# Gated node messages: two matrix products per half batch and their gating, against one product per batch with a gated mixing matrix

### What does this kernel compute?

```python
def gnn(h, adj_in, adj_out, ...):              # h = layernorm(x)
    origin = where(adj_in <= 0, adj_in, 1.0)
    h_in = einsum('mn,bnd->bmd', origin * adj_in, h)
    in_gate = einsum('bnd,do->bno', h, gate_weight) + bias_gate
    msg_in = (h_in + edge_bias) * sigmoid(in_gate)
    h_out = einsum('mn,bnd->bmd', origin.T * adj_out, h)
    out_gate = einsum('bnd,do->bno', h, out_gate_weight) + out_bias_gate
    msg_out = (h_out + out_edge_bias) * sigmoid(out_gate)
    msg_loop = h * sigmoid(einsum('bnd,do->bno', h, loop_gate))
    return relu(msg_in + msg_out + msg_loop)
x = x + gnn(layernorm(x), adj, adj, ...)
# ffn, on h = layernorm(x): feat = mean(h, axis=0); w = softmax(feat @ Wr + br, axis=-1)
# each expert e: relu(bn(h @ W1[e] + b1[e])), relu(bn(. @ W2[e] + b2[e])), . @ Wo[e] + bo[e], summed with w
x = x + ffn(layernorm(x), ...)
```

### What does the change do?

The three gated messages of one batch member become one product: for each member a mixing matrix is built, the in-matrix with rows scaled by the in gate, plus the out-matrix by the out gate, plus the identity by the loop gate. TensorE transposes it, ScalarE copies it, and one F32 product per member (256 columns) adds into banks that ScalarE and VectorE have first filled with the gated edge biases. VectorE makes x1 straight from these banks. The matrices of the next slot are built in unit 3; transposes stand in unit 0, the products in unit 1, x1 in unit 2; gate products move from units 2 and 3 to 1 and 2, and `norm2` of a group from unit 3 to unit 1 of the next slot. The first tile of the expert network is transposed from `x2_buf` in place of a copy loaded from DRAM.

```diff
-            t_ring = sba("t_ring", [P, 2, Q, D])
+            x2_buf = sba("x2_buf", [P, Q, D])
+            mix = sba("mix", [P, Q * P])
+            mixT = sba("mixT", [P, Q * P])
             w_raw = sba("w_raw", [P, WRING, WCOLS])
             z1_odd = sba("z1_odd", [P, HW])
-            in_matT = sba("in_matT", [P, P])
-            out_matT = sba("out_matT", [P, P])
-            ident_r = sba("ident_r", [P, P], F32R)
-            edge_hi = sba("edge_hi", [P, 2, D], F32R)
-            edge_lo = sba("edge_lo", [P, 2, D], F32R)
+            in_mat = sba("in_mat", [P, P])
+            out_mat = sba("out_mat", [P, P])
+            edge = sba("edge", [P, 2, D])
             gate_w = sba("gate_w", [P, NG, D])
             gate_b = sba("gate_b", [P, NG])
...
         bank = ctx.enter_context(nc.psum_tensor("bank", [P, 8, 512], F32))
...
+            def load_x2(t):
+                if isinstance(t, int) and t == 1:
                     sp.wait_ge(s_bn, 4)
-                sp.wait_ge(s_x2st[slot], (t // 2 + 1) * 16 if isinstance(t, int) else t * 8 + (16 - slot * 8))
+                sp.wait_ge(s_xT, t * KC)
+                sp.wait_ge(s_x2st, t * 16 + 16)
                 sp.dma_start(x2_in[:].rearrange("p q d -> p (q d)"),
                              x2_dram[bass.ds(t, 1), :, :].rearrange("a n c -> n (a c)")).then_inc(s_x2in, 16)
...
@@ -505,20 +516,17 @@
                 u0 = first_unit(k, j)
                 head = isinstance(s, int) and s < LAG
                 for i in range(4):
-                    if i == 3 and some(s):
-                        if some(s - 2):
-                            pool.wait_ge(s_x2, s - 1)
-                        rsqrt(1, s, mv2[:, j % 2], rstd2[:, j % 2], shift2[:, j % 2])
                     if some(u0 + i):
                         split1_lo(u0 + i, i % 2, (z1, z1_odd)[i % 2])
+                    if i == 3 and some(s):
+                        rsqrt_x1(s, j % 2)
                     if i == 1 and some(s + 2, NQ):
                         if some(s):
 
-                            pool.wait_ge(s_h, s + 1)
+                            pool.wait_ge(s_h, s * 2 + 2)
                         rsqrt(0, s + 2, mv1[:, j % 2], rstd1[:, j % 2], shift1[:, j % 2])
-                    if i == 0 and some(s - 1):
-                        sum_x2(s - 1, j - 1)
+                    if i == 2 and some(s - 1):
+                        sum_x2(s - 1)
                     if head and s >= -1:
...
                     act.wait_ge(s_l1, (t - 1) * (E * KC))
                 nc.scalar.activation(xh[par][:, c * R:(c + 1) * R], bank[:, b, :], ACT.Copy).then_inc(s_xh, 1)
 
-            def gate_in(s, j, p):
-                act.wait_ge(s_msg, s * 2 + p + 1)
-                if p == 0:
-                    act.wait_ge(s_gate, s + 1)
-                    if some(s - 2):
-                        act.wait_ge(s_acc, s)
-                        act.wait_ge(s_x2st[j % 2], (s // 2) * 16 if isinstance(s, int) else s * 8 - 8 * (j % 2))
-                for q in (2 * p, 2 * p + 1):
-                    ins = nc.scalar.activation(t_ring[:, j % 2, q, :], bank[:, 4, (q % 2) * D:(q % 2 + 1) * D],
-                                               ACT.Copy, scale=gates[:, j % 2, q, 0:1])
-                ins.then_inc(s_t1, 1)
+            def mix_in(s, j):
+                act.wait_ge(s_gate, s + 1)
+                if some(s - 1):
+                    act.wait_ge(s_mixT_ps, s)
+                else:
+                    act.wait_ge(s_setup, 3)
+                for q in range(Q):
+                    ins = nc.scalar.activation(mix[:, q * P:(q + 1) * P], in_mat[:], ACT.Copy,
+                                               scale=gates[:, j % 2, q, 0:1])
+                ins.then_inc(s_mix1, 1)
+            def seed_in(s, j):
+                if some(s - 1):
+                    act.wait_ge(s_x1, s)
+                else:
+                    act.wait_ge(s_bits, 1)
+                    act.wait_ge(s_const, 16 * N_CONST)
+                for q in range(Q):
+                    ins = nc.scalar.activation(out_ps[:, q], edge[:, 0, :], ACT.Copy, scale=gates[:, j % 2, q, 0:1])
+                ins.then_inc(s_seed1, 1)
+            def copy_mixT(s):
+                act.wait_ge(s_mixT_ps, s + 1)
+                if some(s - 1):
+                    act.wait_ge(s_msg, s)
+                nc.scalar.activation(mixT[:], bank[:, 7, :], ACT.Copy).then_inc(s_mixT, 1)
 
             def norm1(s, j, half):
 
                 if half == 0:
                     act.wait_ge(s_rs[0], s + 1)
                     if some(s - 2):
-                        act.wait_ge(s_x1, s - 1)
+                        act.wait_ge(s_msg, s - 1)
                 for q in (2 * half, 2 * half + 1):
                     ins = nc.scalar.activation(h_ring[:, j % 2, q, :], x_ring[:, j % RING, q, :], ACT.Identity,
                                                bias=shift1[:, j % 2, q:q + 1], scale=rstd1[:, j % 2, q:q + 1])
-                if half == 1:
-                    ins.then_inc(s_h, 1)
+                ins.then_inc(s_h, 1)
 
             def norm2(s, j):
 
                 act.wait_ge(s_rs[1], s + 1)
+                if some(s - 1):
+                    act.wait_ge(s_acc, s + 1)
+                    act.wait_ge(s_x2st, s * 16)
+                if isinstance(s, int) and s == 1:
+                    act.wait_ge(s_xT, KC)
                 for q in range(Q):
-                    ins = nc.scalar.activation(t_ring[:, j % 2, q, :], x_ring[:, j % RING, q, :], ACT.Identity,
+                    ins = nc.scalar.activation(x2_buf[:, q, :], x_ring[:, j % RING, q, :], ACT.Identity,
                                                bias=shift2[:, j % 2, q:q + 1], scale=rstd2[:, j % 2, q:q + 1])
                 ins.then_inc(s_x2, 1)
 
@@ -650,7 +680,7 @@
 
                 act.wait_ge(s_prod, s * (Q * NG) + Q * NG)
                 if some(s - 2):
-                    act.wait_ge(s_x1, s - 1)
+                    act.wait_ge(s_seed2, s - 1)
                 nc.scalar.activation(gates[:, j % 2], logit[:, j % 2], ACT.Sigmoid).then_inc(s_gate, 1)
...
                     if isinstance(s, int) and s == LAG and i == 0:
                         act.wait_ge(s_bn, 4)
+                    if i == 0 and some(s):
+                        seed_in(s, j)
                     if some(u0 + i):
                         relu1(u0 + i, e, (z1, z1_odd)[e % 2], 2)
-                    if i < 2 and some(s):
-                        gate_in(s, j, i)
-                    if i < 2 and j % 2 == 1 and some(tn):
-                        x_hi(tn, j // 2, i, 6 + i)
+                    if i == 0 and some(s):
+                        copy_mixT(s)
+                    if i == 3 and some(s + 1, NQ):
+                        sigmoid(s + 1, j + 1)
+                        mix_in(s + 1, j + 1)
+                    if isinstance(s, int) and s == 1:
+                        if i == 3:
+                            x_hi(0, 0, 0, 6)
+                            x_hi(0, 0, 1, 7)
+                    elif i in (0, 2) and j % 2 == 1 and some(tn):
+                        x_hi(tn, j // 2, i // 2, 6 + i // 2)
                     if some(u0 + i - 2):
                         relu2(u0 + i - 2, (e - 2) % E, (2, 3))
                     if i < 2 and some(s + 1, NQ):
                         norm1(s + 1, j + 1, i)
+                    if i == 1 and some(s - 1):
+                        norm2(s - 1, j - 1)
                     if isinstance(s, int) and -1 <= s <= LAG:
                         m = 4 * (s + 1) + i
                         weight_hi(m, m % 2, w_cols(m // 2), m % WRING, m // WRING * 16 + 16)
                     if i == 2 and j == 1 and some(k - 1):
                         weight_hi(None, 2, bass.ds((k - 1) * WCOLS, WCOLS), 0, (NW // WRING + k + 1) * 16)
-                    if i == 3 and some(s):
-                        norm2(s, j)
-                    if i == 3 and some(s + 1, NQ):
-                        sigmoid(s + 1, j + 1)
...
                                            ALU.add).then_inc(s_setup, 1)
             dve.wait_ge(s_setup, 2)
             nc.vector.tensor_tensor(in_mat[:], origin[:], adj_sb[:], ALU.mult).then_inc(s_setup, 1)
-            dve.wait_ge(s_adjT, 1)
-            nc.vector.tensor_tensor(out_matT[:], bank[:, 7, 0:P], origin[:], ALU.mult).then_inc(s_mats, 1)
-            dve.wait_ge(s_inT, 1)
-            nc.vector.tensor_copy(in_matT[:], bank[:, 5, 0:P]).then_inc(s_mats, 1)
-            dve.wait_ge(s_ident, 1)
-            nc.vector.tensor_copy(ident_r[:], ident[:]).then_inc(s_mats, 1)
...
-            def add_out(s, j, p):
-                dve.wait_ge(s_t1, s * 2 + p + 1)
-                for q in (2 * p, 2 * p + 1):
-                    t = t_ring[:, j % 2, q, :]
-                    ins = nc.vector.scalar_tensor_tensor(t, bank[:, 5, (q % 2) * D:(q % 2 + 1) * D],
-                                                         gates[:, j % 2, q, 1:2], t, ALU.mult, ALU.add)
-                ins.then_inc(s_t2, 1)
```

(144 more changed lines are left out.)

133 lines of the change are left out of this document (65 added, 68 removed).

### What does the profiler show before the change?

How to read it: one execution, slowest core, us unless ns; L and a number is a source line. 1 busy time by engine, 2 the same in 40 slices (tenths; PEclk the granted TensorE clock), 3 DMA queues, 4 the chain that set the end, 5 groups by cost and what they waited for, 6 DMA issues and landing times.

```text
span 2410.6 us, 31769 instructions
## 1 busy us (share of the span) xinstructions
PE 2353.6 (98%) x10329; PEld 1892.5 (79%) x10329; DVE 1735.4 (72%) x2878; ACT 1042.7 (43%) x1567; POOL 656.3 (27%) x476
## 2 busy tenths in 40 slices
PE   4899999999999999999999999999999999999998
PEld 2677777777777777888888888888888888888887
DVE  5666566666656655688878878878878878878876
ACT  2566666666666664433233233233233332332332
POOL 4666666666666651000000000000001000000000
PEclk7999999999999999999999999999999999999999
DMA  4343333343433332012222222222222222222221
GB/s 132 118 153 140 144 148 139 136 152 148 153 143 137 133 131 88 9 53 86 72 70 88 70 74 84 70 75 84 70 77 81 70 79 80 70 79 79 70 70 44
DMA packets 95489, 235.31 MB, mean 98 GB/s; under 512 B 8154, under 2 KB 48258, under 8 KB 95362
## 3 DMA queue, kind: packets, MB, share of 16 engines
q1 hardware_dynamic: 94066, 232.98, 27.4%
q10 hardware_dynamic: 1296, 0.66, 0.1%
HBM read 120.36 MB, written 113.25 MB: 97 GB/s over the span
## 4 chain that ended last, share of the span: by engine, by line
PE 94%; DMA 1%; ACT 1%; issue 0%; SPq 0%; DVE 0%; DVEq 0%; ACTq 0%
PE bank L1053 29%; PE bank L1055 29%; PE bank L1060 29%; PE bank L1042 4%; DMA x_in<-x_scratch 1%; PE bank L1029 1%; PE bank L1138 1%; PE bank L1045 1%; PE bank L1043 1%; ACT z L585 0%; SPq L316 0%; ACT t_ring L645 0%; PE bank L1162 0%; PE bank L1180 0%; DVE x_in L930 0%
## 5 line engine op out<-in xcount | busy, mean ns | idle before, releaser
L585 ACT ACTIVATE z<-bank,bn_shift,bn_scale 128x512 f32<-128x512 f32 x904 | 698.8, 779 | 1022.2 <-PE bank L1060 1022.1
L1053 PE MATMUL bank<-h1h,w_hi 128*128 128x512 f32 x1024 | 411.1, 402 | 1.5 <-ACT z L585 1.5
L851 DVE CAST h1h<-z 128x1024 fp32r<-128x1024 f32 x196 | 135.8, 693 | 383.4 <-PE bank L1060 379.8
L1053 PE MATMUL bank<-xh,w_hi 128*128 128x512 f32 x1024 | 400.2, 391 | 6.5 <-ACT z L585 4.7
L1055 PE MATMUL bank<-h1h,w_lo 128*128 128x512 f32 x1024 | 400.5, 391 | 0.0
L1055 PE MATMUL bank<-xh,w_lo 128*128 128x512 f32 x1024 | 399.4, 390 | 0.0
L1060 PE MATMUL bank<-xl,w_hi 128*128 128x512 f32 x1024 | 317.5, 391 | 5.3 <-DVE xl L843 5.3
L1060 PE MATMUL bank<-h1l,w_hi 128*128 128x512 f32 x1024 | 315.6, 389 | 0.0
L540 POOL TENSOR_TENSOR x_def<-x_def,bo_mix 128x1024 f32<-128x1024 f32 x15 | 41.1, 2742 | 816.8 <-DMA x_def<-x_scratch 816.8
L1053 PEld LDWEIGHTS bank<-xh,w_hi 128*128 128x128 f32 x1024 | 192.7, 188 | 49.1 <-issue 5.6
L1060 PEld LDWEIGHTS bank<-xl,w_hi 128*128 128x128 f32 x1024 | 192.9, 189 | 45.9 <-DVE xl L843 5.7
(11 more groups left out here) (113 smaller groups left out, 3713.6 us busy)
## 6 DMA issues: line engine op xcount, KB each, us to landing
z_scratch<-z SPq DMA_DIRECT2D x120, 512.0 KB, 2.7
z2d<-z_scratch SPq DMA_DIRECT2D x120, 512.0 KB, 3.3
x_in<-x_scratch SPq DMA_DIRECT2D x49, 512.0 KB, 4.2
x_ring<-in_x_dram SPq DMA_DIRECT2D x32, 512.0 KB, 4.3
x_scratch<-x_ring SPq DMA_DIRECT2D x32, 512.0 KB, 3.4
x_scratch<-t_ring SPq DMA_DIRECT2D x32, 512.0 KB, 2.9
out_dram<-x_in SPq DMA_DIRECT2D x17, 512.0 KB, 6.1
x_def<-x_scratch SPq DMA_DIRECT2D x15, 512.0 KB, 5.5
```

The source lines that it names most:

```text
L585: return nc.scalar.activation(z, bank[:, b, :], ACT.Relu, bias=bn_shift[:, layer, i:i + 1], scale=bn_scale[:, layer, i:i + 1])
L851: nc.vector.tensor_copy(h1h[:, par], z[:]).then_inc(s_h1h, 1)
L1053: nc.tensor.matmul(dst, w_at(w_hi, n, e, c, h), hi[:, rows], start=(first and c == 0), stop=False)
```

### How fast was the old version?

| | |
|---|---|
| Median of 3 runs | 2410.81 us (2410.43 to 2413.39) |
| Time of the profiled execution | 2412.44 us |
| Its span in the trace | 2410.6 us |
| TensorE products busy | 2353.6 us (98%) |
| VectorE busy | 1735.4 us (72%) |
| ScalarE busy | 1042.7 us (43%) |
| GpSimd busy | 656.3 us (27%) |
| 500 to 700 us (slots): PE, DVE, ACT, POOL busy | 199.88, 125.52, 131.72, 125.75 us |
| 1100 to 1700 us (second stage): the same | 599.22, 483.38, 186.25, 40.23 us |

### Did it help?

Run time went up by 4.8%.

The changed kernel takes 2528.12 us (2526.22 to 2529.14), against 2411.9 us for the kernel before on the same chip: a ratio of 1.0481, 95% interval 1.0463 to 1.0499. It is 116 us slower, where about 49 us faster was forecast.

A forecast was written before the change was run, and what follows sets the result against it. TensorE was taken to bound the kernel: of 2.9 us saved per slot about 1.4 remain after a new wait, 32 x 1.4 = 45 us, plus perhaps a few us at the start, giving 2362 us, range 2312 to 2405 us.

The forecast's parts named there:

- The saving of TensorE's work: TensorE in the slots: cheaper message products remove about 2.9 us per slot, 94 us over 32 slots, if nothing waits.
- A new wait before the transposes: Unit 0 of a slot: TensorE stands about 1 to 3 us for the mixing matrix, whose chain starts late.
- that split, x1, statistics: VectorE after unit 2's ReLUs: split 0.6 us, x1 1.2 us, statistics 1.4 us.
- six gate products: VectorE after the statistics: six gate products take 2.4 to 3.2 us of the chain.
- sigmoid and scaling of the matrices: After the gate products: the sigmoid and four scalings take about 1.5 us more.
- eight updates: End of the chain: eight updates of 128 columns, half of a 256-wide one's 716 ns or somewhat above, 2.4 to 3.6 us.
- TensorE's work beside it: TensorE reaches the transposes after two and a half units of 5.45 us, 13.6 us.
- The first leg: From unit 1's products' end: ScalarE's ReLU, half a norm1, moved norm2 and unit 2's ReLUs, about 5.2 us.
- the way to the other side: GpSimd's sum and splits delay gate products and updates: chain 2 us a slot longer, about 2425 us; slower 0.09.
- the likeliest case: Whole kernel: about 1.4 of 2.9 us a slot remain after TensorE's wait, 45 us; 2362 us predicted.
- The few us that the prediction hoped for at the start: Kernel start: perhaps a few us gained, since the first tile no longer makes a round trip through memory.

### Why was the prediction wrong?

**The main cause.** The change ties TensorE to a serial stretch of VectorE that is longer than the products beside it. In the changed kernel VectorE needs 18.4 us from its split of unit 1 (the copy that makes the high part of a layer's input) to the last update of the mixing matrix. TensorE has 13.5 us of work in that time and stands for the remaining 4.9 us before the transposes of every second slot. In the other slots it stands up to 4.1 us before the low part of a tile's input, which VectorE makes too. On average TensorE stands for 4.6 us a slot, and in the 3 us or so after such a stand its granted clock is at 0.50. The stand before the transposes followed the stretch, whatever had been changed:

| What was changed in the changed kernel | Time us | Stretch us | Stand us | Difference |
|---|---|---|---|---|
| nothing | 2528.1 | 18.4 | 4.92 | 13.5 |
| second half of the gate products ahead of unit 2's split | 2502.6 | 18.5 | 4.97 | 13.5 |
| the same, and GpSimd's sum later | 2434.2 | 16.6 | 3.11 | 13.5 |
| all GpSimd operations later | 2466.9 | 16.5 | 2.95 | 13.5 |
| GpSimd's sum alone later | 2449.5 | 16.3 | 2.81 | 13.5 |
| gate products left out | 2416.8 | 16.2 | 2.66 | 13.5 |
| gate products left out, GpSimd's sum and last split later | 2339.9 | 14.1 | 0.55 | 13.5 |

The difference is TensorE's own work between the two points. In the last row VectorE itself waits for TensorE in 4.3 of the 14.1 us. That it is the same everywhere shows that nothing but this stretch held TensorE there. These are slots without input transposes ahead of the stand; in the others part of the wait lies before the low part of a tile's input, and one slot's stretch does not give the time alone.

**The saving of TensorE's work: right.** The prediction took 2.9 us a slot off. In the only run in which TensorE hardly stands, without the gate products and with GpSimd's sum and last split later, a slot without input transposes takes 24.76 us, of which 0.55 us is standing. That leaves 24.2 us of work against 27.1 us before. The kernel took 2339.9 us, 71 us under the kernel before. That is not the 94 us of the forecast, and not all of it is the saving. In the profiled executions, 73 us apart, 59 us came back from slot 4 to the last slot (2.2 us a slot, since 0.7 us of waits are left), 23 us came back ahead of slot 4, and the stage behind the slots took 9 us more than before. Why that stage is slower, by 9 us here and by 15 us in the changed kernel, no run shows.

**A new wait before the transposes: right in kind, too small.** The prediction gave 1 to 3 us a slot and took about 1.5. It added up a chain of 14.7 to 16.7 us from the end of TensorE's unit 1 and set it against 13.6 us of TensorE's work. Leg by leg, in the slot whose stretch starts at 516.73 us:

| Leg of the chain | Predicted us | Measured us |
|---|---|---|
| to VectorE's split of unit 2 | 5.2 | 5.4 |
| that split, x1, statistics | 3.2 | 3.2 |
| six gate products | 2.4 to 3.2 | 4.6 |
| sigmoid and scaling of the matrices | 1.5 | 1.7 |
| eight updates | 2.4 to 3.6 | 3.5 |
| sum | 14.7 to 16.7 | 18.4 |
| TensorE's work beside it | 13.6 | 13.5 |

The leg that was mis-sized is the gate products: 2.62 us for the first of the six, in place of 0.47, because GpSimd's sum had just begun. The updates came out at the upper edge, 1.2 us of them also GpSimd's doing. The first leg has the right size by luck. It was laid through ScalarE's norm2 and ReLU. But norm2 one unit later left the time at 2527.5 us, and at 2468.6 us against 2466.9 us when GpSimd's operations were moved as well. What fixes this leg is that VectorE's split must wait until TensorE has finished the layer 2 that reads its buffer. It is 5.4 us with the six gate products of unit 1 in it, with these products undisturbed, and with none at all.

**GpSimd: named as the way to the other side, priced at 2 us, and left out of the likeliest case.** GpSimd makes VectorE's operations of a slot 5.5 us longer: two gate products of about 2.6 us in place of 0.47 us, and four updates of 2.37 us in place of 1.14 us. Of this 3.4 us lengthen the stretch, the second product and the updates; the first product meets GpSimd in the leg that TensorE's unit 2 fixes anyway. Moving the sum alone, the same operation at another moment, took the second product back to 0.47 us and gave back 79 us. Moving every GpSimd operation gave back 61 us, less, because VectorE then stood 2 us for TensorE's unit 2 and GpSimd's moved splits met a split of VectorE and the updates. The Trainium skill, SBUF — State Buffer, section Who interferes with whom, says that a VectorE instruction with two inputs in SBUF and a GpSimd instruction that reads SBUF exclude each other, and the one that issued later is blocked until the other ends. The trace agrees: 2.56 us for the gate product that began 0.13 us after a GpSimd operation of 2.40 us. The page counts copies among the instructions that can take the shared ports; a copy of six elements beside GpSimd's sum took 2.37 us, and 0.15 us without it.

**The clock: not in the sum at all.** Filling the stand with 14 useless products a slot kept the granted clock at 1.00 and brought the time from 2528.1 to 2488.5 us. The lower clock therefore cost at least 40 us, nearly as much as the gain that had been forecast. The Trainium skill, TensorE: Matmul & The Clock Gate, Part 1, describes 1.2 GHz as the state of an idle TensorE that activity releases; in the changed kernel a stand of 4.92 us is followed by windows of 2 us at 0.50 and 0.95.

**The sum again, with measured terms.** A slot is now 31.5 us: 24.8 us of TensorE's own work (27.7 less 2.9), 4.6 us of standing (82.3 us in the 17.8 slots of a 560 us window) and 2.1 us more, which I put down to the clock. The run with the filled stand bears this out: its clock is 1.00, and there 24.8 us of work, about 3.1 us of filler and 2.3 us of waits make 30.2 us, which is what a slot took. The forecast was 1.4 us gained a slot, and 3.8 us were lost. Of the 5.2 us between them 3.1 us are the longer stand and 2.1 us the clock. Over the whole kernel it is 99 us in the 27 slots from slot 4 on and 15 us behind the slots. The few us that the prediction hoped for at the start did not come: both kernels reach slot 4 at 128.6 us.

What no run shows is the changed kernel with all its gate products and a stretch under 13.5 us; whether an order exists that gives it was not tried.

### What carries over to other kernels?

When a change takes work off the engine that bounds a kernel and gives it a new operand made by another engine, add up that other engine's queue from the last point at which it waits for the first, everything in program order, and compare it with the first engine's work in the same time. Where the other engine waits for the first a second time inside that stretch, work ahead of that point is free until it fills the gap, and taking it away gains nothing. Price each VectorE operation behind it for the GpSimd operation that its own predecessor releases: a split that wakes GpSimd is followed at once by an operation that must wait for it. And a stand of several us in TensorE costs more than itself here, for the clock behind it.

### What was not expected of the hardware?

A six-element copy took 2.37 us, so narrowing the instruction that met GpSimd gained next to nothing here. Fourteen extra products a slot on TensorE made the kernel 40 us faster. In the slot from 516.73 us GpSimd's splits and sum kept their length, 2.34 to 2.40 us; each had begun before the operation of VectorE that met it. The other way round GpSimd pays: in the kernel before, a split that began 0.08 us after a gate product, at 518.83 us, took 2.65 us.
